# Quantised weights of an attention and feed-forward kernel: unpacked to bytes in the first stage, dequantised by GpSimd alone

**Profiler page.** The page is one execution under the profiler, slowest core; times in us unless marked ns, Lnnn a source line. Parts: engine busy times, 40 slices in busy tenths (PEclk is TensorE's granted clock), DMA queues, the critical chain, the costliest instruction groups (busy, mean ns, idle before and its releaser), DMA issues. The chain is left out here.

```text
span 1222.4 us, 17963 instructions
## 1 busy us (share of the span) xinstructions
PE 1159.9 (95%) x6776; PEld 393.5 (32%) x6776; DVE 826.4 (68%) x988; ACT 735.7 (60%) x1384; POOL 233.3 (19%) x184
## 2 busy tenths in 40 slices
PE   7799979899999999999999999889999999999998
PEld 5344422122222222222222222113444444444443
DVE  6763679899999999999999999822521321331231
ACT  3444338898989989899899999894310310320220
POOL 2233241341212312222032121230600000000000
PEclk9899989999999999999999999999999999999999
DMA  8244432250322322403223132014120020010000
GB/s 271 71 127 129 124 89 78 71 151 33 122 63 62 97 61 62 123 27 114 62 62 113 45 91 90 17 44 172 69 87 17 0 77 26 0 69 34 0 0 34
DMA packets 63794, 91.21 MB, mean 75 GB/s; under 512 B 25016, under 2 KB 33496, under 8 KB 63728
## 3 DMA queue, kind: packets, MB, share of 16 engines
q1 hardware_dynamic: 55648, 64.57, 16.7%
q0 software_dynamic: 6272, 25.41, 6.9%
q10 hardware_dynamic: 1808, 0.35, 0.2%
HBM read 64.25 MB, written 25.75 MB: 74 GB/s over the span
## 5 line engine op out<-in xcount | busy, mean ns | idle before, releaser
L118 DVE TENSOR_REDUCE negmax<-psM 128x1 f32<-128x1024 f32 x512 | 602.7, 1219 | 33.3 <-PE psM L109 28.6
L855 ACT ACTIVATE probs<-psE 128x512 f32<-128x512 f32 x1024 | 528.8, 608 | 56.4 <-PE psE L961 56.1
L961 PE MATMUL psE<-qa,ka 50*128 50x512 f16 x1024 | 310.5, 386 | 19.6 <-ACT probs L855 13.7
L109 PE MATMUL psM<-ka,qa 48*128 48x512 f16 x1024 | 298.3, 384 | 22.2 <-DVE negmax L118 19.3
L973 PE MATMUL psV<-probs,va 128*17 128x512 f32 x2048 | 274.3, 603 | 0.0
L961 PEld LDWEIGHTS psE<-qa,ka 50*128 50x128 f16 x1024 | 76.3, 94 | 338.2 <-ACT probs L855 297.1
L1085 ACT ACTIVATE gated<-psG,sc 128x512 f32<-128x512 f32 (+1 forms) x44 | 30.2, 686 | 211.8 <-PE psU L1157 211.8
L1157 PE MATMUL psG<-xT,wgu 128*128 (+1 forms) x528 | 121.2, 379 | 1.8 <-DVEq L1099 1.8
L1157 PE MATMUL psU<-xT,wgu 128*128 (+1 forms) x528 | 121.2, 379 | 0.0
L1169 PE MATMUL psD<-wd,hT 128*128 128x512 f16 (+1 forms) x528 | 115.3, 379 | 0.0
L1106 DVE SCALAR_TENSOR_TENSOR h<-psU,sc,gated 128x512 f32<-128x512 f32 (+1 forms) x44 | 32.9, 748 | 112.8 <-ACT gated L1085 112.8
(11 more groups left out here) (111 smaller groups left out, 714.0 us busy)
## 6 DMA issues: line engine op xcount, KB each, us to landing
qk_dram<-parts SPq DMA_DIRECT2D x32, 256.0 KB, 2.1
sums_dram<-pv_out SPq DMA_DIRECT2D x32, 256.0 KB, 2.7
qa<-qk_dram SPq DMA_DIRECT2D x96, 64.0 KB, 2.3
ka<-qk_dram SPq DMA_DIRECT2D x96, 64.0 KB, 2.3
qw<-in_L_ffn_qweight_gu POOLq DMA_DIRECT2D x8, 688.0 KB, 5.4
v_dram<-vst SPq DMA_DIRECT2D x16, 272.0 KB, 3.5
va<-v_dram SPq DMA_DIRECT2D x16, 272.0 KB, 3.1
y<-in_L_attn_x SPq DMA_DIRECT2D x4, 1024.0 KB, 11.7
```

What stands on the lines that cost most here:

```text
L109: ins = nc.tensor.matmul(t["psM"][:, r % 2, h * BANK:(h + 1) * BANK], qa[row:row + SPLIT, par, pair, q0:q0 + P], ka[row:row + SPLIT, par, ...
L118: nc.vector.tensor_reduce(t["negmax"][:, (r // PASS) % 2, r % PASS:r % PASS + 1], t["psM"][:, r % 2], axis=AX.X, op=ALU.max, negate=True). ...
L855: nc.scalar.activation(probs[:, k % 3, i], psE[:, exp_slot(k, i) % RING], ACT.Exp, scale=HD ** -0.5).then_inc(ring_free, 1)
L961: nc.tensor.matmul(psE[:, ring_slot(exp_slot(k, i))], ka[row:row + AUG, par, pair, s * P:(s + 1) * P], qa[row:row + AUG, par, pair, half * ...
```

**Timings so far.**

| | before |
|---|---|
| time, median of 3 runs | 1223.74 us (1222.33 to 1226.79) |
| the profiled execution's own time | 1224.17 us |
| its span | 1222.4 us |
| TensorE busy | 1159.9 us (95%) |
| VectorE busy | 826.4 us (68%) |
| ScalarE busy | 735.7 us (60%) |
| GpSimd busy | 233.3 us (19%) |
| mean granted TensorE clock | 0.988 |

**Task.**

```python
xn = layernorm(x)                                   # x: [2, 1024, 512] f32
q, k, v = split_heads(xn @ qkvw + qkvb)             # 32 heads of 16
attn = softmax(q @ k.T / 4) @ v                     # over 1024 keys
attn = merge_heads(attn) @ ow + ob
# 4-bit weights, eight to a uint32 word along the rows, groups of 128 rows:
w_gu = sc_gu[g] * (nibble(qw_gu) - (nibble(qz_gu)[g] + 1))     # [512, 2 * 1376]
w_d  = sc_d[g]  * (nibble(qw_d)  - (nibble(qz_d)[g]  + 1))     # [1376, 512]
gate, up = split(xn @ w_gu)
out = x + attn + (silu(gate) * up) @ w_d
```

**Change tried.** In chunks 1 and 2 of the first stage, 14 items (8 of 128x1376 words, 5 pairs of 128x512 and one single) are loaded by SyncE into two buffers, unpacked by VectorE, one instruction each, and copied to bytes by ScalarE into `nib_gu` and `nib_d`, which stay on chip. The zeros (plus one) and the scales (times their power of two) become fp32 tables in DRAM. In attention GpSimd alone widens the bytes, subtracts, multiplies, and writes both parts, at its own pace; VectorE and ScalarE have no part in it. A few instructions of chunk 0 change places.

```diff
 # norm_and_qkv, sync
+            def load_words(e):
+                if e >= 2:
+                    sp.wait_ge(nibbles_ready, e - 1)
+                if e < GU_ITEMS:
+                    pieces = [(P, qw_gu[e // 2 * P // PACK:(e // 2 + 1) * P // PACK, e % 2 * INTER:(e % 2 + 1) * INTER], slice(0, INTER))]
+                else:
+                    pieces = [(rows_of(f), qw_d[f * P // PACK:(f * P + rows_of(f)) // PACK, :], slice(i * H, (i + 1) * H))
+                              for i, f in enumerate(word_tiles(e))]
+                for rows, src, cols in pieces:
+                    sp.dma_start(words[0:rows, e % 2, cols], src.unsqueeze(1).broadcast_to([rows // PACK, PACK, cols.stop - cols.start]))\
+                        .then_inc(words_loaded[e % 2], 16)
+
             def stores(c, last=False):
                 for m in range(QKM):
                     sp.wait_ge(lo_ready, c * QKM + m + 3)
                     sp.dma_start(qk_out[m, :, :, ds(c * BANK, BANK)], parts[:, m % 4]).then_inc(parts_stored[m % 4], 16)
+                    e = (c - 1) * QKM + m + 2
+                    if 0 <= e < WORDS:
+                        load_words(e)
...
 # norm_and_qkv, scalar
+            def nibbles(e):
+                act.wait_ge(unpacked, e + 1)
...
+                nc.scalar.activation(to, src.bitcast(I32), ACT.Copy).then_inc(nibbles_ready, 1)
...
-                    if m in (1, 3) and first:
-                        w_high(1 + m // 3)
+                    if m in (1, 4) and first:
+                        w_high(1 + m // 4)
+                    e = (c - 1) * QKM + m
+                    if 0 <= e < WORDS:
+                        nibbles(e)
...
 # norm_and_qkv, vector
+            def unpack(e):
+                rows = P if e < WORDS - 1 else FL
+                cols = INTER if e < GU_ITEMS else len(word_tiles(e)) * H
+                v.wait_ge(words_loaded[e % 2], word_loads(e))
+                nc.vector.tensor_scalar(words[0:rows, e % 2, 0:cols], words[0:rows, e % 2, 0:cols], t["shift"][0:rows, 0:1], 15,
+                                        ALU.logical_shift_right, ALU.bitwise_and).then_inc(unpacked, 1)
...
+                    e = (c - 1) * QKM + m
+                    if 0 <= e < WORDS:
+                        unpack(e)
...
 # norm_and_qkv, tensor, chunk 0
-                    turn(1, m - QKM)
+                    for i in ((), (0,), (1,), (2, 3))[m - QKM]:
+                        turn(1, i)
...
 # attention, gpsimd
                 if e + 1 < len(ITEMS):
                     if e >= 1:
-                        pool.wait_ge(shifted_down, e)
                         pool.wait_ge(weighed, e)
-                    if ITEMS[e + 1][0] == "gu":
-                        pool.wait_ge(max_placed[1], ITEMS[e + 1][1] * (UPB // 2 * 16 * HG))
-                    load(e + 1)
-                rows, cols, place = shape(item)
-                s = e % 2
-                pool.wait_ge(unpacked, e + 1)
+                    load_scales(e + 1)
+                if e >= 1:
+                    pool.wait_ge(low_done, e)
+                nc.gpsimd.tensor_copy(w, nib).then_inc(widened, 1)
+                pool.wait_ge(widened, e + 1)
                 pool.wait_ge(z_loaded, 16 * (e + 1))
-                words = qw[0:rows, s, 0:cols].bitcast(I32)
-                nc.gpsimd.tensor_tensor(words, words, zq[0:rows, 0:cols].bitcast(I32), ALU.subtract).then_inc(centred, 1)
+                nc.gpsimd.tensor_tensor(w, w, zq[0:rows, 0:cols], ALU.subtract).then_inc(centred, 1)
...
-                nc.gpsimd.tensor_tensor(wv[0:rows, 0:cols], wv[0:rows, 0:cols], scw[0:rows, s, 0:cols], ALU.mult).then_inc(weighed, 1)
+                pool.wait_ge(s_loaded[e % 2], 16 * (e // 2 + 1))
+                nc.gpsimd.tensor_tensor(w, w, scw[0:rows, e % 2, 0:cols], ALU.mult).then_inc(weighed, 1)
+                pool.wait_ge(weighed, e + 1)
+                nc.gpsimd.tensor_copy(place(0), w).then_inc(high_done, 1)
                 pool.wait_ge(high_done, e + 1)
-                nc.gpsimd.tensor_tensor(place(1), wv[0:rows, 0:cols], place(0), ALU.subtract).then_inc(low_done, 1)
+                nc.gpsimd.tensor_tensor(place(1), w, place(0), ALU.subtract).then_inc(low_done, 1)
...
 # attention, scalar: centred_value and high_part are gone; vector: unpack is gone
-                for e, item, (_, value_at, high_at) in items(n, n == ITERS - 1):
-                    if now in value_at:
-                        centred_value(e, item, value_at.index(now), len(value_at))
-                    if now in high_at:
-                        high_part(e, item, high_at.index(now), len(high_at))
...
-                        for e, item, (unpack_at, _, _) in items(n, last):
-                            if j * KTS + s in unpack_at:
-                                unpack(e, n, item, unpack_at.index(j * KTS + s), len(unpack_at))
```

More of the change, by code:

```diff
@@ L8 @@
 I32 = mybir.dt.int32
+U8 = mybir.dt.uint8
 U32 = mybir.dt.uint32
@@ L37 @@
 H_EXP = 13
-SC_NAMES = ("wq_to16", "wk_to16", "wv_to16", "ctx_to16", "gu_to16", "d_to16", "wo_to16", "gu_to16_neg", "d_to16_neg",
+SC_NAMES = ("wq_to16", "wk_to16", "wv_to16", "ctx_to16", "gu_to16", "d_to16", "wo_to16",
             "q_back", "k_back", "v_back", "gu_back", "up_to_h16", "down_back", "out_back")
@@ L71 @@
 ROWS_AT = 4
+GU_ITEMS = 2 * KT
+D_PAIRS = -(-FT // 2)
+WORDS = GU_ITEMS + D_PAIRS
 def load_qk(eng, t, qk_dram, m, g, b, par):
@@ L87, in load_v, with rows_of, word_tiles, word_loads @@
     eng.dma_start(t["va"][:, par], src).then_inc(t["set_loaded"][par], 16)
+def rows_of(f):
+    return P if f < FT - 1 else FL
+def word_tiles(e):
+    return [] if e < GU_ITEMS else [f for f in (2 * (e - GU_ITEMS), 2 * (e - GU_ITEMS) + 1) if f < FT]
+def word_loads(e):
+    return 16 * sum(max(1, len(word_tiles(i))) for i in range(e % 2, e + 1, 2))
 def lead_tiles(m):
@@ L156, in exp_slot, with norm_and_qkv @@
     return HG * k + i + (min(before // KTS + 1, UNITS - 1) if before >= 0 else 0)
-def norm_and_qkv(nc, t, x, wqkv, bqkv, wo, sc_gu, sc_d, qz_gu, qz_d, gidx_gu, gidx_d, qk_dram, v_dram, zq_gu, zq_d):
+def norm_and_qkv(nc, t, x, wqkv, bqkv, wo, sc_gu, sc_d, qw_gu, qw_d, qz_gu, qz_d, gidx_gu, gidx_d, qk_dram, v_dram,
+                 zq_gu, zq_d, scale_gu, scale_d):
     ctx = ExitStack()
@@ L196, in norm_and_qkv @@
         z_vals = [sb("zg_vals", [GZ, GU_GROUPS * 2 * INTER // GZ], U32), sb("zd_vals", [P, D_GROUPS * H // P], U32)]
+        z_ones = [sb("zg_ones", [GZ, GU_GROUPS * 2 * INTER // GZ], FP32), sb("zd_ones", [P, D_GROUPS * H // P], FP32)]
+        words = sb("words", [P, 2, INTER], U32)
         qk_bias = sb("qk_bias", [P, QKM], FP32)
@@ L214, in norm_and_qkv @@
         wo_loaded, tables_loaded, idx_loaded, bias_loaded = sem("wo_loaded"), sem("tables_loaded"), sem("idx_loaded"), sem("bias_loaded")
-        z_loaded, z_unpacked, z_stored = sem("z_words_loaded"), sem("z_unpacked"), sem("z_stored")
+        z_loaded, z_unpacked, z_ready, tables_stored = sem("z_words_loaded"), sem("z_unpacked"), sem("z_ready"), sem("tables_stored")
+        tables_scaled = sem("tables_scaled")
+        words_loaded = [sem(f"words_loaded{i}") for i in range(2)]
+        unpacked, nibbles_ready = sem("unpacked"), sem("nibbles_ready")
         iota_ready, identb_ready = sem("iota_ready"), sem("identb_ready")
@@ L269, in _ @@
                 stores(j - 2)
-            sp.wait_ge(z_unpacked, 2)
-            for table, vals in ((zq_gu, z_vals[0]), (zq_d, z_vals[1])):
-                sp.dma_start(table.rearrange("g n -> (g n)").rearrange("(p c) -> p c", p=vals.shape[0]), vals[:, :]).then_inc(z_stored, 16)
+            sp.wait_ge(z_ready, 2)
+            sp.wait_ge(tables_scaled, 2)
+            for table, vals in ((zq_gu, z_ones[0]), (zq_d, z_ones[1]), (scale_gu, flat_sg), (scale_d, flat_sd)):
+                sp.dma_start(table.rearrange("g n -> (g n)").rearrange("(p c) -> p c", p=vals.shape[0]), vals[:, :]).then_inc(tables_stored, 16)
             first = S // BANK
@@ L284, in _ @@
                 stores(c, c == CH - 1)
-            sp.wait_ge(z_stored, 32)
+            sp.wait_ge(tables_stored, 64)
             for s in range(4):
@@ L361, in _ @@
             act.wait_ge(bias_ready, 1)
+            def nibbles(e):
+                act.wait_ge(unpacked, e + 1)
+                if e < GU_ITEMS:
+                    to, src = t["nib_gu"][:, e, :], words[:, e % 2, :]
+                else:
+                    f, n = word_tiles(e)[0], len(word_tiles(e))
+                    rows = rows_of(f)
+                    to, src = t["nib_d"][0:rows, f:f + n, :].rearrange("p f n -> p (f n)"), words[0:rows, e % 2, 0:n * H]
+                nc.scalar.activation(to, src.bitcast(I32), ACT.Copy).then_inc(nibbles_ready, 1)
             def chunk(c, first=False, last=False):
@@ L509, in _ @@
             fitted(1, "k_back", MK, BK)
+            w_low(1)
             w_magnitude(2)
@@ L513, in _ @@
             magnitude(MD, flat_sd[:, :])
-            w_low(1)
             largest(2)
```

(104 more changed lines are left out.)

**Forecast.** VectorE was taken to bound attention (ScalarE its last steps) and TensorE to be full in the first stage. From 1224 us, minus 17 in attention, plus 8 in the first stage, gave 1215 us, range 1200 to 1230.

**After the run.** The edit cost 1.3% of the run time.

The changed kernel takes 1240.36 us (median of 4 runs, 1237.20 to 1247.13) against 1223.33 us (4 runs, 1222.33 to 1226.79): ratio 1.0126, 95% interval 1.0083 to 1.0168. It is 17 us slower, where 9 us faster was forecast.

A forecast was written before the change was run, and what follows sets the result against it.

The forecast's parts named there:

- VectorE sets the pace of attention: Attention: VectorE, idle for only 24.8 us, sets the pace, TensorE and ScalarE follow; without unpacking attention is about 17 us shorter.
- Its two parts: Attention: 59 unpacking pieces at 0.27 us hold VectorE's path some 18 us; ScalarE's lost dequantisation slices give 1 or 2 us.
- GpSimd doubles its work, but has the whole stage for it: Attention: GpSimd takes on twice the work but has the whole stage's time; no cost was put on it.
- The first stage costs 8 us: First stage: 14 added items make ScalarE fall behind and the next chunk's turns wait, estimated 8 us over two chunks.
- the right ring: First stage, two word buffers: load (5.4 us), unpacking and copy take about 8.2 us per two items, where two products take 5.
- what the product banks hide: First stage: ScalarE falls behind some 1.6 us per item, past what the four product banks hide.
- The busy time of the items: First stage: each item adds about 0.9 us of work on VectorE and about 1.6 us on ScalarE.
- The strongest way to slower: Whole kernel: ring holds TensorE, its clock falls, attention gives only 12 us: about 1233 us; slower by over 0.5% had 0.17.
- Its ring term: First stage, in the slower case: load, unpacking and copy hold TensorE about 3 us per pair through all seven pairs.

**Why the prediction was wrong.**

Here an item is one piece of packed weights, a unit is one of the 32 rounds of attention, and the split is the pair of VectorE instructions (0.18 us each alone) that once per unit turn the maxima into fp16 parts.

- **The main causes of the 17 us.** Two costs outweigh a real gain. In the first stage two word buffers and SyncE's order bring the words late: with GpSimd kept off the splits, the first copy of the sums still came at 227.0 us instead of 204.2, 22.8 us later. In attention GpSimd's back-to-back instructions hold VectorE's split: 3.8 us ahead of the first copy (which came at 230.9 us) and 19.0 us from the first to the last. Against these 45.6 us stands a gain of 22.7 us, which leaves the 22.9 us by which the two profiled executions differ (the medians differ by 17).
- **VectorE sets the pace of attention, and taking the unpacking out shortens it by about 17 us: the direction was right, the size met partly by luck.** Its two parts, some 18 us for VectorE and 1 or 2 for ScalarE, add to 19 or 20, not 17. With GpSimd kept off the splits, the first to the last copy of the sums took 606.8 us against 629.5 before: 22.7 us. Units of about 20.05 us became 19.66, which makes only some 12 us over 31 units. The rest lies in six units of the kernel before, which the prediction did not name: 21.9, 23.1, 20.7 and 21.0 us at the start, 20.8 and 23.6 near the end. In two of them, those of 21.9 and 23.6 us, VectorE already stood behind a multiply of GpSimd (instructions of 2.18 and 1.99 us); the others were not taken apart.
- **"GpSimd doubles its work, but has the whole stage for it": the step that failed most, a cost put at nothing that came to 22.8 us.** It asked whether GpSimd had the time, not what its instructions stand in the way of, though the trace of the kernel before has the two meetings just named. A VectorE instruction of 0.18 us that meets one of 3.11 us waits for its end, 2.6 us in one case, and 3.5 us where a gather ran ahead of the multiply, with TensorE waiting for its result. TensorE's stops went with a lower granted clock (0.89 on average from 236 to 300 us). With nothing changed but the start of each item, put just after the split, the kernel took 1223.05 us instead of 1240.36, and that stretch had a clock of 1.00. With the start put two maxima ahead of the split it took 1235.26 us, and each met split of 0.88 us made its unit 0.70 us longer.
- **The first stage costs 8 us: the right ring, the term about a third of what was measured.** Without the words at all, chunks 1 and 2 took 33.2 and 32.8 us; in the changed kernel 46.8 and 41.8, so 22.6 us for the items. The prediction had 1.6 us for each of 14 items, which is 22 us, and took it down to 8 for what the product banks hide; no row stood behind that, and 22.6 us were measured. It also left out two things. VectorE runs in order, so the scale exchange that TensorE needs in chunk 1 stood behind an unpacking without words (8.16 us of TensorE); with the unpacking moved behind it a stop of the same length stood elsewhere. And SyncE issues in order, so one load in chunk 2 stood behind 13 others (a wait of 16.3 us). A third buffer took chunk 1 from 46.4 to 36.0 us and left chunk 2 at 40.0; issue by ScalarE took chunk 2 from 41.8 to 35.4 and left chunk 1 at 46.0. Each acts on its own chunk, and with 10.4 and 6.4 us they would make up most of the 22.6 us if they add, which was not tried. The remaining 6 us or so, which has the items' own work and what waits were left in it, was not taken apart.
- **The busy time of the items (0.9 us on VectorE and 1.6 on ScalarE each): near enough and beside the point.** Large ones took 0.92 to 0.94 us on VectorE, one 1.38, and 1.35 on ScalarE. In the windows of the first stage the engines are hardly fuller than before.
- **The strongest way to slower was put at 1233 us, by the ring and by an attention that gives 12.** Its ring term, 3 us for each of seven pairs of items, is 21 us, close to the 22.6 measured, though part of that was SyncE's order. The attention side was off: it didn't gain too little, it lost by meetings with GpSimd, and gave 3.7 us net.
- With both costs reduced, by the later start and a third buffer, the kernel took 1213.49 us against 1229.9 of the kernel before on that chip (0.9858, 0.9790 to 0.9926), and all four of its runs (1211.93 to 1216.55) lie below every run of the kernel before. The moved work does pay once it meets nothing. The third buffer together with issue by ScalarE was not tried.

**What to carry to other kernels.**

Work given to GpSimd off the critical path is not free while VectorE has short SBUF instructions on it: look at which of them GpSimd's long ones overlap, and start GpSimd's work on the semaphore of the last of them. The trace of the kernel before can show it in advance, as a short VectorE instruction that once lasts ten times its usual length and ends with one of GpSimd's. When in-order engines take on loads with few buffers, don't sum busy times but follow, buffer by buffer, when the load is issued (what stands ahead of it in the issuing queue) and what stands behind the instruction that waits for it. Moving that instruction only moves the stop, as long as the buffers stay as few.

**What the runs showed of the hardware.**

- A VectorE instruction of 16 elements per partition in SBUF (0.18 us alone) lasted until GpSimd's running instruction had ended, within 0.05 us, whether that was a multiply or a cast; two such in a row waited for two of GpSimd's. Reductions from PSUM at the same time kept 1.18 us.
- The wait can pass one instruction of GpSimd: a split that began during a gather of 0.98 us lasted until the multiply 0.02 us behind it had ended, 3.64 us in all.
- It goes by phase: where the split began 0.19 us before the end of a cast it took 0.24 us, although GpSimd was at work for 97 of 144 us.
- Two loads of 256 KB cost SyncE's queue 1.2 us to issue, and 12 loads of 64 KB 5.4 us, enough to make a later load the late one.
